# A decoder's linear attention merged into one block, half behind half, with its neighbours' norm halves inside

**Profiler page.** How to read it: one execution, slowest core, us unless ns; L and a number is a source line. 1 busy time by engine, 2 the same in 40 slices (tenths; PEclk the granted TensorE clock), 3 DMA queues, 4 the chain that set the end, 5 groups by cost and what they waited for, 6 DMA issues and landing times. The chain is left out here.

```text
span 1680.9 us, 22317 instructions
## 1 busy us (share of the span) xinstructions
PE 1465.4 (87%) x8381; PEld 693.6 (41%) x8381; DVE 1064.9 (63%) x2678; ACT 658.7 (39%) x939; POOL 214.4 (13%) x228
## 2 busy tenths in 40 slices
PE   2898889996777899999999998999988879998884
PEld 2232444443544344446443333345435633335352
DVE  6796655548966677774654893466555466764555
ACT  3465452223335033333533664534213145554531
POOL 3000000001000623332000000000000012332000
PEclk9799899997889989999999998999997589999997
DMA  5000000003000010000002000000010000000000
GB/s 219 1 1 1 1 1 0 1 15 132 1 0 1 6 45 1 1 1 2 1 0 110 1 1 1 0 1 1 0 75 0 1 1 1 1 1 1 1 1 13
DMA packets 4073, 27.15 MB, mean 16 GB/s; under 512 B 384, under 2 KB 2432, under 8 KB 2944
## 3 DMA queue, kind: packets, MB, share of 16 engines
q1 hardware_dynamic: 2912, 25.22, 3.7%
q10 hardware_dynamic: 1056, 0.52, 0.1%
HBM read 25.21 MB, written 0.52 MB: 15 GB/s over the span
## 5 line engine op out<-in xcount | busy, mean ns | idle before, releaser
L955 DVE TENSOR_REDUCE maxima<-banks 128x1 f32<-128x512 f32 (+4 forms) x640 | 363.2, 603 | 112.8 <-PE banks L802 106.2
L1120 ACT ACTIVATE big<-banks 128x1024 f32<-128x1024 f32 (+2 forms) x320 | 294.3, 960 | 265.9 <-PE banks L845 94.0
L830 PE MATMUL banks<-big 32*128 32x512 f32 (+6 forms) x1280 | 233.0, 615 | 17.2 <-DVE big L976 12.9
L802 PE MATMUL banks<-big 32*128 32x77 bf16 (+6 forms) x1024 | 156.2, 293 | 19.2 <-DVE negmaxT L978 4.5
L868 PE MATMUL banks<-big,v_heads 128*9 128x512 f32 (+7 forms) x1024 | 160.5, 573 | 6.3 <-ACT heads_out L1015 3.2
L1737 DVE TENSOR_TENSOR big<-big,banks 128x512 f32<-128x512 f32 (+1 forms) x116 | 79.7, 687 | 113.4 <-PE banks L1588 91.1
L802 PEld LDWEIGHTS banks<-big 32*128 32x128 bf16 (+1 forms) x1024 | 56.0, 95 | 180.4 <-DVE maxima L955 94.8
L1713 ACT ACTIVATE big<-banks 128x512 f32<-128x512 f32 (+1 forms) x116 | 69.0, 595 | 145.1 <-PE banks L1587 144.9
L1618 PE MATMUL banks<-big,moe_weights 128*128 128x512 f32 (+1 forms) x232 | 120.0, 601 | 3.4 <-DVE big L1746 3.4
L613 POOL TENSOR_TENSOR rstd<-mean_var,minus_half 128x4 f32<-128x4 f32 x34 | 35.3, 1037 | 639.7 <-DVE mean_var L530 639.7
L830 PEld LDWEIGHTS banks<-big 32*128 32x128 f32 (+3 forms) x1280 | 73.0, 178 | 70.3 <-ACT big L1120 23.7
(11 more groups left out here) (426 smaller groups left out, 2191.5 us busy)
## 6 DMA issues: line engine op xcount, KB each, us to landing
moe_weights<-in_moe SPq DMA_DIRECT2D x1, 4864.0 KB, 14.8
moe_weights<-in_moe SPq DMA_DIRECT2D x1, 4768.0 KB, 22.5
moe_weights<-in_moe SPq DMA_DIRECT2D x1, 3264.0 KB, 10.5
moe_weights<-in_l3x SPq DMA_DIRECT2D x1, 3072.0 KB, 10.0
late_weights<-in_l2x SPq DMA_DIRECT2D x1, 2048.0 KB, 7.8
moe_weights<-in_l SPq DMA_DIRECT2D x1, 1234.0 KB, 13.1
rows<-in_rows SPq DMA_DIRECT2D x1, 1152.0 KB, 8.1
late_weights<-in_turned SPq DMA_DIRECT2D x1, 1152.0 KB, 17.6
```

What stands on the lines that cost most here:

```text
L802: last = nc.tensor.matmul(RING[n % NR][:, x * klen:x * klen + last_key(t)], q[rows, t * P:(t + 1) * P], ks[rows, 0:last_key(t)], start=Tru ...
L830: last = nc.tensor.matmul(SC[pair % 2][0:size, j % 2, n0:S], ks[rows, i * P:i * P + size], q[rows, n0:S], start=True, stop=turned)
L955: nc.vector.tensor_reduce(dst, src, AX_X, ALU.max).then_inc(ring_free.up(), 1)
L1120: nc.scalar.activation(E[pair % NEP][0:size, :, n0:S], SC[pair % 2][0:size, :, n0:S], ACT.Exp, scale=scale).then_inc(exp_ready.up(), 1)
```

**Old kernel.**

| | us |
|---|---|
| median of 3 runs | 1684.78 (1677.17 to 1686.99) |
| the profiled execution | 1682.57 |
| its span | 1680.9 |
| PE busy | 1465.4 (87%) |
| DVE busy | 1064.9 (63%) |
| ACT busy | 658.7 (39%) |
| POOL busy | 214.4 (13%) |

**Computes.**

```python
x = _layernorm(x + _L2_ffn_ref(x, ...), axis=-1)      # 32 experts and a shared one
x = _layernorm(x + _L3_attn_ref(x, ...), axis=-1)     # here
...
# inside _L3_attn_ref: H, F = (16, 32), HD = 8
qkv = x @ w_qkv.T
q, k, v = jnp.split(qkv, 3, axis=-1)                  # to 16 heads of 8
q_f = jax.nn.elu(jnp.einsum('bhnd,hdf->bhnf', q, proj)) + 1.0
k_f = jax.nn.elu(jnp.einsum('bhnd,hdf->bhnf', k, proj)) + 1.0
kv = jnp.einsum('bhnf,bhnd->bhfd', k_f, v)
attn = jnp.einsum('bhnf,bhfd->bhnd', q_f, kv)
k_sum = jnp.sum(k_f, axis=2)
z = 1.0 / (jnp.einsum('bhnf,bhf->bhn', q_f, k_sum) + EPS_ATTN)
attn = attn * z[..., None]
x = residual + attn @ w_out.T + b_out
x = _layernorm(x, gamma, beta)
h = jax.nn.gelu(x @ w1.T + b1, approximate=False)
x = _layernorm(x + h @ w2.T + b2, gamma, beta)
```

**Modification.** The five attention blocks become one. The experts' block leaves its norm's second half to it. Half 0 of the tokens is projected, its features and key-values made and its numerators divided before half 1's, with TensorE's work of one half placed between the other's features. Jobs run keys first, then queries, for each half. Of every three minima two are made on ScalarE, as `Relu` of -z followed by `exp` of its negative in the same tile; VectorE makes the third as before. All projections are emptied by ScalarE. The feature ring has three PSUM banks in place of four. Masks and divisions act on four heads' groups and two token tiles at a time. The first front transposes and product of the attention's own norm stand between the features of half 1. The removed body of the function is the one shown above and is left out here.

```diff
-    return Norms(c, turned_back(c, c.outT), [step], base, sums=(7, 3), turned=(7, None, 6, None), fronts=(7, 4))
+    return Norms(c, turned_back(c, c.outT), [step], base, sums=(7, 2), turned=(7, None, 6, None), fronts=(7, 4))
...
+    own = experts_norm(c, Norm(c.X, turned=[(c.XT, None, None)]), c.X).leave_second()
     moe(c, c.XT[:], c.m("L2_routerT"), E, parts, [owners[:, i * P:(i + 1) * P] for i in range(E // 2)], fill, "silu", c.outT[:],
-        Routing(score, choose, lambda pe, half: None, lambda pool: None), prior, experts_norm(c, Norm(c.X, turned=[(c.XT, None, None)]), c.X), loads=["moe2", "l3"], context=ContextNorm(c, "L3_xattn_a2_"),
-        load=["l3x"])
+        Routing(score, choose, lambda pe, half: None, lambda pool: None), prior, own, loads=["moe2", "l3"],
+        context=ContextNorm(c, "L3_xattn_a2_"), load=["l3x"])
+    return own
...
-def layer3_attention(c):
+def layer3_attention(c, left):
     nc = c.nc
     qT, kT = c.big1(0, TOK), c.big1(TOK, TOK)
     qf = c.big3(0, 4 * TOK).rearrange("p (k t) -> p k t", k=4)
     kf = c.big3(4 * TOK, 4 * TOK).rearrange("p (t f) -> p t f", t=NT)
     V = c.VH[:, 0:NT * 4 * 33].rearrange("p (t h e) -> p t h e", t=NT, h=4)
+    tmp = c.big2(0, 3 * S).rearrange("p (z t) -> p z t", z=3)
+    kv = c.big2(2 * TOK, 4 * B * 36).rearrange("p (b k e) -> p b k e", k=4, b=B)
+    rc = c.big2(3 * TOK - 256, 128).rearrange("p (t h) -> p t h", h=4)
+    Y = c.Y8f.rearrange("p (t h d) -> p t h d", h=4, d=8)
+    w, proj, mask = c.m("L3_wqkvT"), c.m("L3_proj"), c.m("block_kv")
+    x1T = c.big3(0, TOK)
+    own = Norms(c, product_of(c, c.yT8, c.m("L3_woutT")), [Norm(c.XN, turned=[(x1T, c.col("L3_attn_gamma"), c.col("L3_attn_beta"))])],
+                c.X, row=c.row("L3_attn_b_out"), front=Front(c.Y8, c.yT8[:, 0])).leave()
+    Z, IN, KV, NUM = [c.bank[i] for i in (0, 1, 7)], [c.bank[3], c.bank[5]], [c.bank[4], c.bank[6]], [c.bank[3], c.bank[5]]
+    jobs = [(half, who, i) for half in range(2) for who in "kq" for i in range(4)]
+    by_act = [s % 3 < 2 for s in range(len(jobs))]
+    lows = [s for s in range(len(jobs)) if not by_act[s]]
+    (made, emptied, ones_ready, z_ready, low_ready, e_ready, f_ready, kv_made, kv_ready, num_made, y_ready, act_step, step) = (counter(c, n) for n in (
+        "in_made", "in_emptied", "ones_ready", "z_ready", "low_ready", "e_ready", "f_ready", "kv_made", "kv_ready", "num_made", "y_ready", "act_step",
+        "dve_step"))
+    part = lambda half: slice(half * S, (half + 1) * S)
     with nc.Block() as block:
         @block.tensor
         def _(pe):
+            def project(u):
+                half, x = u // 3, c.XT[:, part(u // 3)]
+                if u >= 2:
+                    pe.wait_ge(emptied.sem, emptied.at(u - 1))
+                if u % 3 < 2:
+                    last = nc.tensor.matmul(IN[u % 2][:, :], w[:, u % 3 * P:(u % 3 + 1) * P], x, start=True, stop=True)
+                else:
+                    for t in range(ST):
+                        last = nc.tensor.matmul(IN[u % 2][:, t * P:(t + 1) * P], x[:, t * P:(t + 1) * P], w[:, 2 * P:3 * P], start=True, stop=True)
+                last.then_inc(made.up(), 1)
+            def features(s):
+                half, who, i = jobs[s]
+                if s % 8 in (0, 4):
+                    pe.wait_ge(emptied.sem, emptied.at(3 * half + (2 if who == "k" else 1)))
+                if s >= 3:
+                    pe.wait_ge(f_ready.sem, f_ready.at(s - 2))
                 if who == "q":
+                    last = nc.tensor.matmul(Z[s % 3][:, :], proj[:, i * P:(i + 1) * P], qT[:, part(half)], start=True, stop=True)
                 else:
+                    t = half * ST + i
+                    last = nc.tensor.matmul(Z[s % 3][:, :], kT[:, t * P:(t + 1) * P], proj, start=True, stop=True)
                 last.then_inc(z_ready.up(), 1)
+            def key_values(half):
+                pe.wait_ge(emptied.sem, emptied.at(3 * half + 3))
+                pe.wait_ge(ones_ready.sem, ones_ready.at(1))
+                pe.wait_ge(f_ready.sem, f_ready.at(8 * half + 4))
+                for j in range(4):
+                    for k in range(ST):
+                        t = half * ST + k
+                        last = nc.tensor.matmul(KV[half][:, j * 33:(j + 1) * 33], kf[:, t, j * P:(j + 1) * P], V[:, t, j, :], start=(k == 0),
+                                                stop=(k == ST - 1))
+                last.then_inc(kv_made.up(), 1)
+            def attend(half):
+                pe.wait_ge(kv_ready.sem, kv_ready.at(half + 1))
+                pe.wait_ge(f_ready.sem, f_ready.at(8 * half + 8))
+                if half:
+                    pe.wait_ge(y_ready.sem, y_ready.at(2))
+                for k in range(ST):
+                    t = half * ST + k
+                    for j in range(4):
+                        last = nc.tensor.matmul(NUM[k // 2][:, k % 2 * 144 + j * 36:k % 2 * 144 + (j + 1) * 36], qf[:, j, t * P:(t + 1) * P],
+                                                kv[:, half, j, :], start=True, stop=True)
+                    if k % 2:
+                        last.then_inc(num_made.up(), 1)
+            project(0)
+            for _ in left.product_second(pe):
+                pass
+            project(1)
+            project(2)
+            for s in range(5):
+                features(s)
+            left.turn_half(pe, 1)
+            features(5)
+            left.await_moved(pe, 1)
+            for u in range(3, 6):
+                project(u)
+            features(6)
+            features(7)
+            key_values(0)
+            for s in range(8, 12):
+                features(s)
+            attend(0)
+            for s in range(12, 14):
+                features(s)
+            heads = own.pe_first(pe, lambda pe, b: pe.wait_ge(y_ready.sem, y_ready.at(2 * b + 2)))
+            next(heads)
+            for s in range(14, 16):
+                features(s)
+            key_values(1)
+            for _ in heads:
+                pass
+            attend(1)
+        @block.scalar
+        def _(act):
+            def empty(u):
+                half = u // 3
+                act.wait_ge(made.sem, made.at(u + 1))
+                if u % 3 < 2:
+                    done = nc.scalar.copy((qT, kT)[u % 3][:, part(half)], IN[u % 2][:, :])
+                else:
+                    done = nc.scalar.copy(V[:, half * ST:(half + 1) * ST, :, 0:32].rearrange("p t h e -> p (t h) e"),
+                                          IN[u % 2][:, :].rearrange("p (t e) -> p t e", e=32))
+                done.then_inc(emptied.up(), 1)
+            for u in range(3):
+                empty(u)
+            for s in range(len(jobs)):
+                e = tmp[:, s % 3, :]
+                if by_act[s]:
+                    act.wait_ge(z_ready.sem, z_ready.at(s + 1))
+                    seq(act, act_step, nc.scalar.activation(e, Z[s % 3][:, :], ACT.Relu, scale=-1.0))
+                    nc.scalar.activation(e, e, ACT.Exp, scale=-1.0).then_inc(e_ready.up(), 1)
+                else:
+                    act.wait_ge(low_ready.sem, low_ready.at(lows.index(s) + 1))
+                    nc.scalar.activation(e, e, ACT.Exp).then_inc(e_ready.up(), 1)
+                if s == 4:
+                    left.move_half(act, 1)
+                if s == 5:
+                    for u in range(3, 6):
+                        empty(u)
         @block.vector
         def _(dve):
             def low(s):
+                if s < len(jobs) and not by_act[s]:
+                    dve.wait_ge(z_ready.sem, z_ready.at(s + 1))
+                    nc.vector.tensor_scalar(tmp[:, s % 3, :], Z[s % 3][:, :], 0.0, None, ALU.min).then_inc(low_ready.up(), 1)
+            def feature(s):
+                half, who, i = jobs[s]
+                low(s + 1)
+                dve.wait_ge(e_ready.sem, e_ready.at(s + 1))
+                d = qf[:, i, part(half)] if who == "q" else kf[:, half * ST + i, :]
+                nc.vector.scalar_tensor_tensor(out=d, in0=Z[s % 3][:, :], scalar=0.0, in1=tmp[:, s % 3, :], op0=ALU.max,
+                                               op1=ALU.add).then_inc(f_ready.up(), 1)
+            def own_heads(half):
+                dve.wait_ge(kv_made.sem, kv_made.at(half + 1))
+                bank = KV[half][:, 0:132].rearrange("p (k e) -> p k e", k=4)
+                nc.vector.tensor_tensor(kv[:, half, :, 0:32], bank[:, :, 0:32], mask[:, 0:32].unsqueeze(1).broadcast_to([P, 4, 32]), ALU.mult)
+                nc.vector.tensor_tensor(kv[:, half, :, 32:36], bank[:, :, 32:33].broadcast_to([P, 4, 4]),
+                                        mask[:, 32:36].unsqueeze(1).broadcast_to([P, 4, 4]), ALU.mult).then_inc(kv_ready.up(), 1)
+            def divide(half):
+                for pair in range(2):
+                    g = 2 * half + pair
+                    dve.wait_ge(num_made.sem, num_made.at(g + 1))
```

(54 more changed lines are left out.)

**Effect.** Faster: a run takes 1.6% less time than it did.

| | us |
|---|---|
| before, median of 4 runs | 1685.88 (1677.17 to 1687.07) |
| after, median of 4 runs | 1657.32 (1654.85 to 1660.30) |
| ratio | 0.9841 (95% interval 0.9808 to 0.9875) |
| span before, after | 1680.9, 1653.4 |

A forecast was written before the change was run, and what follows sets the result against it. The 72 us stretch was taken as bound by VectorE in the features, then TensorE at half clock; 6 + 18.5 + 5 + 21 (5 overlapped) + 10 gave about 55 us, 17 less: 1667 us, range 1656 to 1678.

The forecast's parts named there:

- First feature product after 6 us: Start of the attention stretch: half 0's projections start while half 1's norm runs, hiding about 10 us before the first feature.
- Sixteen features in 18.5 us, second projections and bubbles in 5, and half of the narrow products: Middle of the stretch: 18.5 us for features, 5 for second projections; narrow products 21 us at mixed clock, 5 overlapping.
- the clock to fall in the features behind narrow work: TensorE in the new stretch: some half clock expected again once narrow products run, also slowing features behind them.
- The rest of the narrow products and 10 us for front, division and handovers, 20.5 us in all: End of the stretch: what remains of 21 us of narrow products, plus 10 us for front, division and handovers.
- a full clock throughout: TensorE in the new stretch: at full clock throughout it would be near 47 us, against about 55 expected.
- half clock: TensorE in the new stretch: with half clock nearly throughout it would take 64 us, against about 55 expected.
- ScalarE's minima give no gain in pitch, the limit only moves: Feature tiles: eleven minima move to ScalarE, 1.1 to 1.2 us per feature, the limit moving from VectorE to ScalarE.
- The strongest way to the other side, a rectifier that shares no table with the exponential: ScalarE's eleven alternating pairs: two table loads of 1.28 us each, 28 us more on ScalarE, a time near 1696 us.

The follow-up runs named there:

- second comparison: The changed kernel unaltered, timed again against the kernel before on another chip: 1653.20 us, ratio 0.9845 (0.9807 to 0.9883).

**Why the prediction was right, and where it fell short.**

**The outcome.** I forecast 1667 us, 17 us off the kernel, in a range of 1656 to 1678. It measured 1657.32 us in place of 1685.88, ratio 0.9841 (0.9808 to 0.9875), and 0.9845 in a second comparison. Direction and range held, but the gain was 28.6 us, 1.7 times the forecast, and the time lies only 1.3 us above the lower end of the range. The spread of a kernel's runs is wider than that, so that the range held was in part luck.

**The main cause.** The stretch from the last expert copy to the second front transposes went from 72.2 to 43.7 us, all of the gain. Two parts of like size make up most of it, the clock in the narrow products (12.9 us) and the earlier start (13.2 us). The main cause is TensorE's clock in the narrow products (33 or 36 columns each) of key-values and numerators. They ran at 1.2 GHz for 27.7 us before, and take 14.8 us now, nearly all at 2.4 GHz, with wide feature products between them. Two runs bear this out. With the new block's narrow products put behind all features, they took 23.5 us, the stretch grew by 11.6 us, and 10.1 of those were clock. In the kernel before, with the 3.5 us of idle time ahead of its narrow products filled and one wide product of no use behind every second group of them, the profiled execution kept the granted clock at 1.00, its narrow products took 15.1 us, and the stretch was 7.8 us shorter in spite of twelve added products. That was the fastest of four executions; the medians are only 2.6 us apart, so the clock may not have stayed up in the others. Filling the idle time alone gave 2.2 us of stretch: the clock fell all the same, within the narrow work.

**The other part** is the start. Projecting half 0 while half 1's norm runs brought the first feature product from 17.7 to 4.5 us behind the copy. With the norm finished ahead of the block again it came at 12.5 us, and the stretch grew by 7.3 us; the other 5.2 us belong to projecting one half alone and to the joined blocks. The parts don't add up strictly, as each also moves the clock.

**The terms of the forecast, one by one.**

- *First feature product after 6 us:* 4.5 us. Right.
- *Sixteen features in 18.5 us, second projections and bubbles in 5, and half of the narrow products:* together about 29 us (18.5 + 5 + 10.5 - 5 for overlap). From the first feature product at 1255.90 to the last one's end at 1285.40 it was 29.5 us. Right as a sum. I had also expected the clock to fall in the features behind narrow work, and it did once: eight matmuls of 512 columns took 5.40 us, where four took 1.96 at full clock.
- *The rest of the narrow products and 10 us for front, division and handovers, 20.5 us in all:* this step was too large. From 1285.40 to 1295.11 it is 9.7 us. Some 3 of the 10.8 us too much are in the narrow products, whose clock I had put too low, and the rest in the 10 us of small steps, of which 2.4 show. The last key-values, the product and the last numerators take 3.5, 1.0 and 3.9 us at nearly full clock, and the handover 1.4. I had named a full clock throughout as possible, near 47 us, but put the likeliest case between it and half clock. And I charged 10 us for steps that the change had placed inside the features: the front transposes (0.60 us) and half 0's division end before the last features do.
- *ScalarE's minima give no gain in pitch, the limit only moves:* the pitch was as forecast, a rectifier and an exponential of 0.60 and 0.63 us, 1.16 to 1.26 us from tile to tile. The conclusion was wrong. With all minima on VectorE the stretch was 52.4 us, 8.8 longer, or 4.5 against a second profile of the changed kernel, taken of a slower execution. VectorE's queue then has the next tile's minimum ahead of this tile's maximum; where numerators stood ahead of that tile's product on TensorE, it waited 3.1 us, the division came late, and TensorE idled for 2.4 us, after which its clock was down (3.49 in place of 2.07 us for two query features). I costed passes and not what a queue holds back.
- *The strongest way to the other side, a rectifier that shares no table with the exponential:* the trace has one table load of 1.28 us in the block, and rectifier and exponential alternate without another. By the Trainium skill, "ScalarE: Activation LUTs", section "Table sets: the hidden batching unit", cheap functions such as relu are in every set. The trace agrees: one load for 27 passes.

**What stays open.** In a second profile of the changed kernel, the clock fell some 4 us earlier and the last numerators took 6.88 us in place of 3.85. Its eight executions of both comparisons spread from 1648.8 to 1660.5 us. Where the clock falls differs from one execution to the next, and no run here settles what decides it. Each stretch told here is that of one execution, so parts of 2 or 3 us are not settled by it. The ratios to the kernel before order the runs in the same way: 0.9841 and 0.9845 for the changed kernel, 0.9880 with the norm put back, 0.9887 with all minima on VectorE, 0.9900 with the narrow products behind the features, each uncertain by 0.0017 to 0.0038.

**What to carry to other kernels.**

Where a stage of narrow matmuls stands by itself and its rows show half the granted clock, price it at both clocks, and look for wide products that are free to stand between its groups; in this kernel TensorE was busy for 5.00 of 5 us at a granted clock of 0.50, so a full busy share was no sign that the clock was up. When blocks are merged, charge each small step (a transpose, a division, a sum) where its place in the new queues puts it, not at the end. On an engine that works in order, ask of each early operation what it waits for and which finished work it keeps from leaving.

**What the runs showed of the hardware.**

- Narrow products alone did not hold TensorE's clock. In the kernel before with its gap filled, TensorE was busy for 5.00 of 5 us in the key-values, with granted clocks of 0.70 and then 0.50, and it stayed at half clock through 13.84 us of numerators without a gap. In one execution with a wide product (two matmuls, 1.1 us) behind each 1.9 us of them, the clock was 1.00 for the whole of both stages.
- The Trainium skill, "TensorE: Matmul & The Clock Gate", Part 1, puts it that "the default state is throttled, and activity releases the throttle". The trace agrees for wide work: in the feed-forward block of the changed kernel eight matmuls of 512 columns took 5.69 us, starting at half clock, and the next eight of that line 3.79 us. In the narrow stages the trace differs: there TensorE was busy and the clock was down.
- One group of 32 narrow matmuls took 3.66 us at full clock and 6.88 to 7.02 us at half clock, and one within which the clock changed took 5.98 us: here the length of such a group alone tells which clock it had.
